# A two-layer graph convolution: a look for finished node ranges takes at most one of them

## The edit

The looks among the groups call `finish_one` instead of `finish`: it tests whether a complete range has not been done, does one such range and counts it, with no loop. The call after the last group of a layer still loops over everything left. TensorE and VectorE are changed in the same way, so their order stays matched.

```diff
--- before.py
+++ after.py
@@ -670,6 +670,11 @@
                             dense(i)
                         pe.reg_mov(fin, until)
 
+                def finish_one(until):
+                    with pe.If(pe.snap(fin) < pe.snap(until)):
+                        dense(pe.snap(fin, min_val=0, max_val=NW - 1))
+                        pe.reg_add(fin, fin, 1)
+
                 def one_group(i, builds=False):
                     group(l, i, GB, builds)
                     if i == R - 1:
@@ -683,7 +688,7 @@
                         if builds and i % 2:
                             chunk(CJ)
                         if i % 2:
-                            finish(row_of(i)[3])
+                            finish_one(row_of(i)[3])
 
                 if l == 0:
                     chunk_row()
@@ -715,7 +720,7 @@
                 for i in range(TAIL_GROUPS):
                     one_group(i % R)
                     if i % 2:
-                        finish(row_of(i % R)[3])
+                        finish_one(row_of(i % R)[3])
                 pe.reg_mov(until, NW)
                 finish(until)
                 last()
@@ -1089,6 +1094,11 @@
                             dense(i)
                         v.reg_mov(fin, until)
 
+                def finish_one(until):
+                    with v.If(v.snap(fin) < v.snap(until)):
+                        dense(v.snap(fin, min_val=0, max_val=NW - 1))
+                        v.reg_add(fin, fin, 1)
+
                 def four(builds=False, w=None):
                     for i in range(4):
                         group(l, i, GB, builds and i % 2 == 1)
```

## The program it belongs to

```python
def _sage_conv(x, src, dst, W_l, b_l, W_r):
    msgs = x[src]
    agg = jax.ops.segment_sum(msgs, dst, num_segments=N_NODES)
    deg = jax.ops.segment_sum(jnp.ones((src.shape[0],), x.dtype), dst, num_segments=N_NODES)
    mean = agg / jnp.maximum(deg, 1.0)[:, None]
    return mean @ W_l + b_l + x @ W_r
h = jax.nn.relu(_sage_conv(x, src, dst, W1_l, b1, W1_r))
h = jax.nn.relu(_sage_conv(h, src, dst, W2_l, b2, W2_r))
out = h @ W3 + b3
x = _layernorm(x + out, axis=-1)
```

## Baseline

| | value |
|---|---|
| median of 3 runs | 3479.47 us (3472.67 to 3479.57) |
| the profiled execution's own time | 3487.17 us |
| its span | 3485.4 us |
| PE busy | 2821.9 us (81%) |
| PEld busy | 2327.4 us (67%) |
| POOL busy | 2414.8 us (69%) |
| DVE busy | 1467.9 us (42%) |
| ACT busy | 483.7 us (14%) |
| mean granted TensorE clock | 0.928 of full speed |
| chain that ended last, by engine | PE 26%, POOL 23%, issue 17%, DVEq 13%, DMA 10%, DVE 7% |

### Profiler output for the unedited kernel

How to read it: one execution, slowest core, us unless ns; L and a number is a source line. 1 busy time by engine, 2 the same in 40 slices (tenths; PEclk the granted TensorE clock), 3 DMA queues, 4 the chain that set the end, 5 groups by cost and what they waited for, 6 DMA issues and landing times.

```text
span 3485.4 us, 62735 instructions
## 1 busy us (share of the span) xinstructions
PE 2821.9 (81%) x13209; PEld 2327.4 (67%) x13210; DVE 1467.9 (42%) x3299; ACT 483.7 (14%) x1411; POOL 2414.8 (69%) x2455
## 2 busy tenths in 40 slices
PE   4878898798788799798666778888878889888856
PEld 2555677677577577687554657777767777777745
DVE  7665455455455454433332333333333333333333
ACT  2001101001101111111100111121111111111112
POOL 2667676576677577677665777777777777777765
PEclk7899999999999999999888899999999999999988
DMA  3344776676576577576654446766757757757664
GB/s 83 106 138 131 222 219 191 184 239 208 172 228 210 161 227 237 179 228 207 190 175 121 123 122 195 214 196 195 224 168 213 223 174 221 216 175 223 208 198 147
DMA packets 496439, 652.87 MB, mean 187 GB/s; under 512 B 184189, under 2 KB 414579, under 8 KB 493140
## 3 DMA queue, kind: packets, MB, share of 16 engines
q0 software_dynamic: 117504, 321.02, 31.2%
q1 hardware_dynamic: 298036, 254.07, 23.6%
q10 hardware_dynamic: 80800, 76.82, 7.2%
HBM read 581.29 MB, written 70.40 MB: 187 GB/s over the span
## 4 chain that ended last, share of the span: by engine, by line
PE 26%; POOL 23%; issue 17%; DVEq 13%; DMA 10%; DVE 7%; PEld 2%; ACT 1%; PEldq 1%; SPq 1%; ACTq 0%; POOLq 0%
POOL ring L405 23%; PE ps L486 14%; PE ps L557 5%; DMA ring<-z_rows,scol 3%; DVEq L888 2%; PE psY L601 2%; DMA scratch<-in_x 2%; DMA work<-in_x 2%; DVE oh L942 1%; DVEq L908 1%; DVE oh L900 1%; PE psY L590 1%; PEld ps L486 1%; DVE acc L878 1%; DMA scratch<-z_rows 1%
## 5 line engine op out<-in xcount | busy, mean ns | idle before, releaser
L486 PE MATMUL ps<-ring,oh 128*125 128x257 f32 (+1 forms) x6416 | 1621.8, 405 | 404.8 <-DMA ring<-z_rows,scol 184.6
L486 PEld LDWEIGHTS ps<-ring,oh 128*125 128x125 f32 x6416 | 1250.2, 200 | 692.6 <-issue 493.5
L405 POOL DMA_INDIRECT ring<-in_x,scol x1224 | 1208.4, 987 | 621.0 <-issue 346.1
L405 POOL DMA_INDIRECT ring<-z_rows,scol x1224 | 1205.8, 985 | 425.7 <-issue 358.9
L900 DVE SCALAR_TENSOR_TENSOR oh<-dcol,cf,iota 128x500 f32<-128x500 int16 x802 | 593.8, 740 | 987.2 <-PE ps L486 749.8
L557 PE MATMUL ps<-scratch 128*125 128x257 f32 (+1 forms) x2000 | 491.9, 394 | 44.0 <-DMA scratch<-in_x 29.7
L557 PEld LDWEIGHTS ps<-scratch 128*125 128x125 f32 x2000 | 460.4, 295 | 70.5 <-DMA scratch<-in_x 32.1
L878 DVE TENSOR_TENSOR acc<-ps,acc x806 | 339.4, 421 | 290.0 <-issue 238.1
L531 PE MATMUL psB<-oh 128*128 (+1 forms) x540 | 164.4, 400 | 98.4 <-DVE oh L942 96.4
L1200 ACT COPY work<-psY 125x256 f32<-125x256 f32 x100 | 37.3, 373 | 1381.1 <-PE psY L590 1381.1
L1235 ACT ACTIVATE work<-psT 128x250 f32<-128x250 f32 x100 | 37.7, 377 | 1229.1 <-PE psT L652 1229.0
(11 more groups left out here) (119 smaller groups left out, 1140.3 us busy)
## 6 DMA issues: line engine op xcount, KB each, us to landing
scratch<-counts SPq DMA_DIRECT2D x200, 312.5 KB
scratch<-in_x SPq DMA_DIRECT2D x114, 512.0 KB, 4.2
scratch<-z_rows SPq DMA_DIRECT2D x114, 512.0 KB, 4.4
counts<-scratch SPq DMA_DIRECT2D x25, 1250.0 KB
work<-in_x ACTq DMA_DIRECT2D x200, 125.0 KB
ring<-in_x,scol POOLq DMA_INDIRECT x1224
ring<-z_rows,scol POOLq DMA_INDIRECT x1224
scratch<-in_x SPq DMA_DIRECT2D x114, 128.0 KB, 4.5
```

The lines of the kernel that those rows point to most:

```text
L405: pool.indirect_dma_start(ring[:, slot, b, 0:D], None, rows_dram, bass.IndirectOffsetOnAxis(scol[:, n - C0:n - C0 + 1], 0)).then_inc(rows[ ...
L486: mm = pe.matmul(psA[0:WN, bass.ds(bank, W)], oh[:, 2 * (slot % 2) + later, b, :], ring[:, slot, b, 0:W], start=(b == 0), stop=(b == nb - 1))
```

## Timing with the edit

The edit saved 1.6% of the run time.

The changed kernel takes 3420.17 us (median of 4 runs, 3412.66 to 3427.48), against 3476.07 us for the kernel before (4 runs, 3472.60 to 3479.57). The ratio is 0.9839, with a 95% interval of 0.9808 to 0.9870: 56 us faster.

A forecast was written before the change was run, and what follows sets the result against it. Layer 1 was taken as bound by TensorE and VectorE together, layer 2 as paced mostly by the gathers. Some 15 us from layer 1 and 5 us from layer 2 gave 3479.5 - 20, about 3459 us, range 3432 to 3482 us.

The forecast's parts named there:

- Layer 1 is bound by TensorE and VectorE together, and the gathers wait for ring slots.: Layer 1: TensorE and VectorE set the pace; gathers wait 204.0 us for ring slots that TensorE has not freed.
- The second range is dear because TensorE waits for its x rows and VectorE for the transposes of the range before.: Layer 1, back-to-back ranges: TensorE stands 25.6 us, VectorE 62.4 us, each in 16 places; some 15 us come back.
- late one-hot tiles: Layer 1: VectorE, held by the transposes, makes the next groups' one-hot tiles later; estimated at 10 us.
- The loop around each range goes too.: Looks of both layers: the loop around each range disappears; no time of its own was given.
- In layer 2 some 5 of 49.7 us come back.: Layer 2: TensorE waits 49.7 us, 28 times, for one-hot tiles; gathers have little slack, so some 5 us return.
- At the end nothing changes; 153 looks suffice.: Layer ends: 153 looks a layer suffice for 100 ranges; two remain for the final loop, 2.3 us apart; no change.
- The feared way to a slower kernel: Delayed range lengthens a busier look or stays queued at layer ends, 3 to 4 us each: 3488 us; slower 0.14.

## Review

### Why the prediction was right in direction and too small

The kernel became 56 us faster (ratio 0.9839, 0.9808 to 0.9870), where 20 us were forecast, 15 in layer 1 and 5 in layer 2. The main cause is twofold, in about equal parts (a split of the medians, rough by some us). First, the second range of a look is put off by two groups: with that alone, and a loop of one trip kept around each range, the kernel took 3446.6 us, 26 us less than before. Second, the loop itself is gone from every look: the other 26 us, to the 3420.2 us of the change.

- **"Layer 1 is bound by TensorE and VectorE together, and the gathers wait for ring slots."** Right. These waits of GpSimd in layer 1 fell from 206.0 to 150.4 us, by 55.6 us, and the layer became 55.2 us shorter in the two profiled executions.
- **"The second range is dear because TensorE waits for its x rows and VectorE for the transposes of the range before."** The mechanism is right, and its size was too small. The forecast took 25.6 us of TensorE's waits and 10 us for late one-hot tiles and kept 15 us of them for layer 1. With two ranges a look left as they were, a second buffer for the x rows shortened layer 1 by 13.6 us, and a second one for the mean, which ends VectorE's wait of 62.4 us, by another 13.5 us: 27.1 us in all. Putting off the second range, with the loop kept, shortened layer 1 by 32.2 us in the two profiled executions, of which the one of before was 11 us above its median; over both layers it gave 26 us by the medians, against the forecast 20. Whether two ranges in one piece are dear beyond these waits is not shown. At one look they held TensorE for 8.3 us while the full ring stopped the gathers for 5.38 us. Without a loop, one range a look instead of two shortened layer 1 by 44.3 us, 17 us more than the waits; but the kernel with two also made a second test at every look, 16.6 us more of VectorE's sequencer time in layer 1.
- **"The loop around each range goes too."** This is the step that failed: it was named and not priced. Put back around one range a look, on both engines, the loop cost 26.4 us; on VectorE alone 18.6 us, on TensorE alone 6.3 us, the last within the spread of the runs. On VectorE it is 221 ns of register and branch instructions a range, which the profile does not count as busy, and 98 ranges a layer make 21.7 us. Nearly all of it fell in layer 1 while VectorE built the count matrices (layer 1 26.5 us longer, layer 2 1.2 us, with VectorE's loop). The loop put back has two register steps more than the old one: the rows of before make 2 x 95 + 45 + 43 + 36 = 314 ns for a look with one range, not 361 ns. At 47 ns for 98 ranges that is 4.6 us in layer 1, an estimate, by which the loop's share is rather too large and the other too small.
- **"In layer 2 some 5 of 49.7 us come back."** Too low in the profiled pair: the layer became 19.4 us shorter, GpSimd's ring waits fell from 44.2 to 26.5 us, and TensorE's waits for one-hot tiles from 49.7 to 15.8 us. The pair overstates the gain, since the profiled execution of before was longer than its timed runs and that of the changed kernel the shortest of its own.
- **"At the end nothing changes; 153 looks suffice."** Right. Two ranges were left for the last loop before and after, and no queue had built up.

The feared way to a slower kernel, a delayed range that lengthens a later look, did not come: the second of a pair found groups to overlap with 13.9 us later.

How the loop is taken out matters too. With the step without a loop written twice at each look, to keep two ranges a look, the kernel took 3488.6 us, 16 us more than before, although its layer 1 was 10.9 us shorter: the end of layer 2 lost 15.5 us in a loop whose body had grown. In that loop the queue that carries instructions moved 17 packets within 105 us, and none in the changed kernel; four turns took 110.7 us instead of 92.6 us. Another kernel with the same doubled steps, and x rows and mean ahead, moved none there and took 93.0 us, so the doubled body alone does not decide it; what does is open.

### What to carry to other kernels

Rare side work that meets a tightly fed main loop is best given out one piece at a time: the price of a second piece at once is the waits between the two, on each engine that has one. Where short loops stand around single pieces of work, price their register and branch instructions on each engine by the sequencer's rows, since no busy time shows them, and ask in which stage that engine sets the pace: here 221 ns a range cost 18.6 us on VectorE, and 214 ns a range on TensorE 6.3 us, which is within the spread. Taking a loop out by copying its body can cost more than the loop; the rows of the instruction queue inside the loop around it tell whether it does.

### What the hardware showed unexpectedly

One wait of TensorE cost more than its length. In the look of before with the longest wait for x rows, the rows of TensorE are:

```profile
992.75 1.07 PE L616 MATMUL psT<-cf,work 125*128 125x125 f32 x4 [4.79 <-DMA work<-in_x]
993.87 3.48 PE L486 MATMUL ps<-ring,oh 128*125 128x257 f32 x8
...
1003.68 1.90 PE L486 MATMUL ps<-ring,oh 128*125 128x257 f32 x8
```

The table of the same stretch by windows (window and its length, then busy us of PE, PEld, DVE, ACT and POOL with their instructions, the granted clock of TensorE as a share of full speed, the DMA share and GB/s):

```profile
970.00:988.00 18.00, 17.68 (x98) 15.35 (x97) 8.32 (x22) 2.44 (x7) 13.83 (x14) 1.00 0.78 248
988.00:993.00 5.00, 0.24 (x2) 0.28 (x3) 2.33 (x4) 0.00 (x0) 0.94 (x1) 0.71 0.71 252
993.00:997.00 4.00, 3.95 (x12) 2.95 (x12) 0.00 (x0) 1.09 (x3) 1.34 (x2) 0.51 0.28 93
997.00:1006.00 9.00, 9.00 (x43) 7.81 (x42) 5.85 (x13) 0.00 (x0) 7.17 (x7) 1.00 0.73 205
```

The granted clock was 1.00, the upper of its two levels (2.4 GHz), until TensorE stood still for 4.79 us. It was 0.71 on average over the 5 us with that wait, 0.51 in the next 4 us, which is the lower level (1.2 GHz), and 1.00 again after that. The first group after the wait took 3.48 us instead of 1.90 us, and the transposes 1.07 us instead of 0.59 to 0.62 us: the wait of 4.79 us cost some 2 us more than its length. The other waits for x rows were shorter, 2.9 us at most.
